# Layer norm 1 turned by DMA transposes, x loads on ScalarE's queue, V in groups of 512 columns, residual kept in spent V rows

**Profile.** The page is one execution under the profiler, slowest core; times in us unless marked ns, Lnnn a source line. Parts: engine busy times, 40 slices in busy tenths (PEclk is TensorE's granted clock), DMA queues, the critical chain, the costliest instruction groups (busy, mean ns, idle before and its releaser), DMA issues.

```text
span 2206.3 us, 27786 instructions; the slowest of 8 cores (2186.8 to 2206.3 us)
## 1 busy us (share of the span) xinstructions
PE 2142.3 (97%) x10976; PEld 1058.7 (48%) x10976; DVE 595.6 (27%) x953; ACT 352.9 (16%) x610; POOL 150.4 (7%) x288
## 2 busy tenths in 40 slices
PE   4999999999999799899999999999999999999999
PEld 2545656565565344344444444444444444444444
DVE  4533565656566555100000000000000001010101
ACT  2322333333433200000000000000000000000000
POOL 1000000000000100000000000000000000000000
PEclk9999999999999899999999999999999999999999
DMA  9423696887767979744444444444444365556551
GB/s 227 156 58 59 101 122 104 124 107 108 104 103 130 166 137 186 137 77 77 77 77 77 77 77 77 77 77 76 77 76 77 68 123 119 110 109 120 118 109 63
DMA packets 223327, 228.41 MB, mean 104 GB/s; under 512 B 174432, under 2 KB 174560, under 8 KB 220640
## 3 DMA queue, kind: packets, MB, share of 16 engines
q0 software_dynamic: 40896, 142.62, 39.1%
q1 hardware_dynamic: 182304, 84.01, 20.1%
HBM read 302.09 MB, written 16.78 MB: 145 GB/s over the span
## 4 chain that ended last, share of the span: by engine, by line
PE 91%; DMA 4%; SPq 4%; DVE 1%; issue 0%; DVEq 0%
PE psA L524 10%; PE psA L518 10%; PE psA L510 10%; PE psW L356 10%; PE psW L510 5%; PE psW L524 5%; PE psB L524 5%; PE psW L518 5%; PE psB L510 5%; PE psW L346 5%; PE psB L518 5%; PE psW L368 5%; PE psA L318 3%; PE psW L407 3%; SPq L846 2%; PE psA L389 2%
## 5 line engine op out<-in xcount | busy, mean ns | idle before, releaser
L524 PE MATMUL psA<-wd,hidden 128*128 128x512 bf16 x1024 | 253.6, 379 | 0.0
L510 PE MATMUL psA<-h,wg 128*128 128x512 bf16 x1024 | 231.5, 379 | 1.2 <-DMA wg<-wg_t 1.2
L518 PE MATMUL psA<-h,wu 128*128 128x512 bf16 x1024 | 231.5, 379 | 0.0
L356 PE MATMUL psW<-h,wk 128*128 128x512 bf16 x1024 | 230.3, 379 | 0.0
L510 PEld LDWEIGHTS psA<-h,wg 128*128 128x128 bf16 x1024 | 100.3, 98 | 122.1 <-issue 1.7
L518 PEld LDWEIGHTS psA<-h,wu 128*128 128x128 bf16 x1024 | 100.4, 98 | 120.7
L524 PEld LDWEIGHTS psA<-wd,hidden 128*128 128x128 bf16 x1024 | 100.2, 98 | 120.8
L356 PEld LDWEIGHTS psW<-h,wk 128*128 128x128 bf16 x1024 | 100.2, 98 | 117.4
L706 DVE TENSOR_TENSOR hidden<-silu,psA 128x512 bf16<-128x512 bf16 x64 | 43.9, 688 | 394.5 <-PE psA L518 385.9
L524 PE MATMUL psW<-wd,hidden 128*128 128x512 bf16 x512 | 143.1, 379 | 0.0
L524 PE MATMUL psB<-wd,hidden 128*128 128x512 bf16 x512 | 143.1, 379 | 0.0
(11 more groups left out here) (95 smaller groups left out, 1790.8 us busy)
## 6 DMA issues: line engine op xcount, KB each, us to landing
wg<-wg_t POOLq DMA_DIRECT2D x64, 512.0 KB, 5.2
wu<-wu_t POOLq DMA_DIRECT2D x64, 512.0 KB, 5.2
wd<-wd_t POOLq DMA_DIRECT2D x64, 512.0 KB, 5.3
xt<-xkv SPq DMA_DIRECT2D x16, 1024.0 KB, 6.2
wq<-wq_t POOLq DMA_DIRECT2D x16, 512.0 KB, 7.8
wk<-wk_t POOLq DMA_DIRECT2D x16, 512.0 KB, 7.8
xr<-xkv POOLq DMA_DIRECT2D x16, 512.0 KB, 9.1
x2r<-x2s SPq DMA_DIRECT2D x32, 256.0 KB, 7.0
```

The source lines that it names most:

```text
L356: mm = pe.matmul(bank(k, b), sb["wk"][:, cc, :], h1[:, cc, c * 512:(c + 1) * 512], start=(cc == 0), stop=(cc == NKT - 1))
L510: mm = pe.matmul(bank(k, 2 * (f % 4)), sb["wg%d" % (hc % 3)][:, c, :], sb["h2"][:, c, hf * 512:(hf + 1) * 512], start=(c == 0), stop=(c == ...
L518: mm = pe.matmul(bank(k, 2 * (f % 4) + 1), sb["wu%d" % (hc % 3)][:, c, :], sb["h2"][:, c, hf * 512:(hf + 1) * 512], start=(c == 0), stop=( ...
L524: return pe.matmul(bank(k, tt), sb["hidden"][:, hc, tt * 128:(tt + 1) * 128], sb["wd%d" % (w % 8)][:, hc % 4, :], start=(hc == 0), stop=(h ...
```

**Starting point.**

| what | value |
|---|---|
| time, median of 3 | 2214.05 us (2211.37 to 2295.92) |
| the profiled execution's own time | 2207.7 us |
| span of the profiled core (3) | 2206.3 us; cores 2186.8 to 2206.3 |
| PE busy | 2142.3 us (97%) |
| DMA engines' share, GB/s, 20 to 30 us | 1.04, 233 |
| DMA engines' share, GB/s, 60 to 100 us | 0.42, 146 |
| first TensorE matmul | 19.69 us |
| first x tile's statistics start (VectorE) | 6.62 us |
| first q matmul (V of heads 0 to 7 done) | 163.73 us |
| queue q1 (SyncE's) | 84.01 MB, 20.1% of 16 engines' span |
| x tile load | 1024 KB each, 16 of them |
| granted clock, 760 to 780 us | 0.61 |

**Reference program.**

```python
def _layernorm(x, axis=-1, eps=1e-5):
    m = jnp.mean(x, axis=axis, keepdims=True)
    v = jnp.var(x, axis=axis, keepdims=True)
    return (x - m) / jnp.sqrt(v + eps)
...
    # x: [4, 2048, 2048]; 16 heads of 128; causal; hidden 8192
    x = x + _L0_attn_ref(_layernorm(x, axis=-1), L0_attn_wq, L0_attn_wk, L0_attn_wv, L0_attn_wo)
    x = x + _L0_ffn_ref(_layernorm(x, axis=-1), L0_ffn_w_gate, L0_ffn_w_up, L0_ffn_w_down)
    return x
```

**Patch.** Layer norm 1 is turned by a DMA transpose per tile on SyncE's queue, out of four `htm` buffers, straight into `h1`; `eye`, the turning matmuls and ScalarE's copies go. The x loads move to ScalarE's queue, with five buffers. The V weights of heads 0 to 3 come in two halves of 256 columns, and the first three tiles take the first half and then the second; heads 4 to 7 begin at tile 7 instead of 4. V of heads 8 to 15 is done in 32 units of one key tile by 512 columns (six ahead of head 0) instead of two key tiles by 256, from one weight buffer in place of two. The residual's second half stays in spent V rows, and both halves are written to `x2s` during the FFN. `wob` is loaded in step with head 15's scores, its second half after the last `p` has landed, and head 15's own P V chunks move later among the projection chunks. The FFN's first weight buffers are moved.

```diff
+    "xt3":    (X0 + 57344, [128, D], F32),
+    "xt4":    (V0 + 57344, [128, D], F32),
+    "htm0":   (V0 + 40960, [128, D], BF16),
+    "htm1":   (V0 + 45056, [128, D], BF16),
+    "htm2":   (V0 + 49152, [128, D], BF16),
+    "htm3":   (V0 + 53248, [128, D], BF16),
+
+    "wvb":    (X0, [128, NKT, 512], BF16),
...
-    def turn(n, groups):
-        for g in groups:
-            at = 4 * n + g
-            if g == 0:
-                pe.wait_ge(k.v_norm, n + 1)
-            if at >= 2:
-                pe.wait_ge(k.a_t, at - 1)
-            for i in range(4):
-                c = 4 * g + i
-                mm = pe.matmul(bank(k, 6 + g % 2, i * 128, (i + 1) * 128),
-                               sb["htm%d" % (n % 2)][:, c * 128:(c + 1) * 128], eye[:, :],
-                               start=True, stop=True)
-            mm.then_inc(k.p_t, 1)
+    def turned(t):
+        pe.wait_ge(k.d_h1[t % 4], 16 * (t // 4 + 1))
+
+    def v_pair(t, p):
+
+        if p == 0:
+            turned(t)
+        for c in range(NKT):
+            if t == 0 and c % 8 == 0:
+                pe.wait_ge(k.d_wva[2 * p + c // 8], 16)
+            mm = pe.matmul(bank(k, t, 256 * p, 256 * p + 256), h1[:, c, t * 128:(t + 1) * 128],
+                           sb["wva0"][:, c, 256 * p:256 * p + 256], start=(c == 0), stop=(c == NKT - 1))
+        if p == 1:
+            mm.then_inc(k.p_va[0], 1)
 
     def v_tile(t, g):
-        pe.wait_ge(k.a_t, 4 * t + 4)
-        if t >= 3:
-            pe.wait_ge(k.a_va if g == 0 else k.v_va, t - 2)
+        turned(t)
+        if t >= 4:
+            pe.wait_ge(k.a_va if g == 0 else k.v_va, t - 3)
         for c in range(NKT):
-            if t == 0 and c % 4 == 0:
-                pe.wait_ge(k.d_wva[4 * g + c // 4], 16)
-            mm = pe.matmul(bank(k, 3 * g + t % 3), h1[:, c, t * 128:(t + 1) * 128],
+            if g == 1 and t == 0 and c % 4 == 0:
+                pe.wait_ge(k.d_wva[4 + c // 4], 16)
+            mm = pe.matmul(bank(k, t % 4 if g == 0 else 4 + (t + 2) % 4), h1[:, c, t * 128:(t + 1) * 128],
                            sb["wva%d" % g][:, c, :], start=(c == 0), stop=(c == NKT - 1))
         mm.then_inc(k.p_va[g], 1)
 
-    pe.wait_ge(k.d_eye, 16)
-    for n in range(NKT):
-        turn(n, (0, 1))
-        if n >= 1:
-            v_tile(n - 1, 0)
-        turn(n, (2, 3))
-        if n >= 4:
-            v_tile(n - 4, 1)
-    v_tile(15, 0)
-    for t in range(12, 16):
+    for n in range(3):
+        v_pair(n, 0)
+    for n in range(3):
+        v_pair(n, 1)
+    for n in range(3, NKT):
+        v_tile(n, 0)
+        if n >= 7:
+            v_tile(n - 7, 1)
+    for t in range(9, NKT):
...
+        t = u % 16
+        for cc in range(NKT):
+            if t == 0 and cc % 4 == 0:
+                pe.wait_ge(k.d_wvb[cc // 4], 16 * (u // 16 + 1))
+            mm = pe.matmul(bank(k, b), h1[:, cc, t * 128:(t + 1) * 128], sb["wvb"][:, cc, :],
...
+    for u in range(6):
+        v_unit(u)
...
-    wo_a(7)
-    wo_a(8)
+    for m in range(7, 11):
+        wo_a(m)
     pv_chunk(15, 0)
-    wo_a(9)
-    wo_a(10)
+    for m in range(11, 14):
+        wo_a(m)
     pv_chunk(15, 1)
-    for m in range(11, 16):
-        wo_a(m)
+    wo_a(14)
+    wo_a(15)
...
+    stats(0)
+    norm(0)
+    stats(1)
+    for n in range(1, NKT):
+        if n + 1 < NKT:
+            stats(n + 1)
+        norm(n)
+        if n >= 9:
+            v_tile_copy(n - 9)
...
+    def x_load(n):
+        if n >= 5:
+            act.wait_ge(k.v_norm, n - 4)
+        act.dma_start(out=sb["xt%d" % (n % 5)][:, :],
+                      in_=k.xkv[n * 128:(n + 1) * 128, :]).then_inc(k.d_x[n % 5], 16)
...
-            sp.wait_ge(k.v_norm, n - 2)
-        sp.dma_start(out=sb["xt%d" % (n % 3)][:, :],
-                     in_=k.xkv[n * 128:(n + 1) * 128, :]).then_inc(k.d_x[n % 3], 16)
-        if n == 0:
-            sp.dma_start(out=sb["eye"][:, :], in_=k.eye[:, :]).then_inc(k.d_eye, 16)
-        if n == 2:
-            sp.dma_start(out=sb["mask"][:, :], in_=k.msk[:, :]).then_inc(k.d_msk, 16)
+        sp.wait_ge(k.v_norm, n + 1)
+        sp.dma_start_transpose(out=sb["h1"][:, :, n * 128:(n + 1) * 128],
+                               in_=sb["htm%d" % (n % 4)][:, :]).then_inc(k.d_h1[n % 4], 16)
...
-        rows = slice(pos * 128, (pos + 1) * 128)
-        sp.wait_ge(k.v_add, 4 * pos + 4)
-        sp.dma_start(out=k.x2s[rows, 0:1024], in_=sb["x2a"][:, pos, :]).then_inc(k.d_spa, 16)
-        sp.dma_start(out=k.x2s[rows, 1024:2048], in_=sb["x2b%d" % (pos % 3)][:, :]).then_inc(k.d_spb[pos % 3], 16)
         sp.wait_ge(k.v_n2, 2 * pos + 2)
         sp.dma_start_transpose(out=sb["h2"][:, :, pos * 128:(pos + 1) * 128],
                                in_=sb["h2tm%d" % (pos % 2)][:, :]).then_inc(k.d_h2[pos], 16)
+
+
+    for pos in range(NQ):
+        rows = slice(pos * 128, (pos + 1) * 128)
+        sp.wait_ge(k.p_u, 2 * pos + 6)
+        sp.dma_start(out=k.x2s[rows, 0:1024], in_=sb["x2a"][:, pos, :]).then_inc(k.d_spa, 16)
+    for pos in range(NQ):
+        rows = slice(pos * 128, (pos + 1) * 128)
+        sp.wait_ge(k.p_u, 2 * pos + 22)
+        sp.dma_start(out=k.x2s[rows, 1024:2048], in_=sb["x2b"][:, 2 * pos:2 * pos + 2, 0:512]).then_inc(k.d_spb, 16)
...
+    for p in range(2):
+        for cc in range(2):
+            pool.dma_start(out=sb["wva0"][:, 8 * cc:8 * cc + 8, 256 * p:256 * p + 256],
+                           in_=k.wva[p, cc, :, :, :]).then_inc(k.d_wva[2 * p + cc], 16)
+    pool.wait_ge(k.v_norm, 4)
+    for cc in range(4):
+        pool.dma_start(out=sb["wva1"][:, 4 * cc:4 * cc + 4, :],
+                       in_=k.wvm[cc, :, :, :]).then_inc(k.d_wva[4 + cc], 16)
     pool.dma_start(out=sb["wq"][:, :, :], in_=k.wq[0, :, :, :]).then_inc(k.d_wq, 16)
     pool.dma_start(out=sb["wk"][:, :, :], in_=k.wk[0, :, :, :]).then_inc(k.d_wk, 16)
     pool.wait_ge(k.p_va[0], 16)
-    for pair in range(2):
-        pool.dma_start(out=sb["wv%d" % pair][:, :, :], in_=k.wvp[pair, :, :, :]).then_inc(k.d_wv[pair], 16)
+    wvb_load(0)
...
+        if h == 4:
+            chunk_done(n_v(14))
+            chunk_done(n_v(15))
+            wvb_load(1)
...
+        pool.wait_ge(k.p_s, 8 * 15 + of + 1)
         pool.dma_start(out=sb["wob"][:, of, :], in_=k.wob[of, :, :]).then_inc(k.d_wob, 16)
-    xr_load(3)
-    for of in range(8, 16):
+        if of in (3, 5, 7):
+            xr_load((of + 3) // 2)
+    for i in range(NQ):
+        pool.wait_ge(k.d_pt[i], 16 * NH)
+    xr_load(6)
+    for of in range(8, 12):
         pool.dma_start(out=sb["wob"][:, of, :], in_=k.wob[of, :, :]).then_inc(k.d_wob, 16)
-    for j in range(4, 11):
+    xr_load(7)
+    for of in range(12, 16):
+        pool.dma_start(out=sb["wob"][:, of, :], in_=k.wob[of, :, :]).then_inc(k.d_wob, 16)
+    for j in range(8, 11):
...
-    for j in range(11, 16):
-        xr_load(j)
+    xr_load(11)
+    gate_up(1, True)
+    xr_load(12)
+    gate_up(1, False)
+    xr_load(13)
+    gate_up(2, True)
+    xr_load(14)
+    xr_load(15)
     pool.wait_ge(k.v_add, 24)
-    gate_up(1, False)
-    pool.wait_ge(k.p_wo, 22)
-    gate_up(1, True)
-    pool.wait_ge(k.v_add, 28)
-    gate_up(2, True)
-    pool.wait_ge(k.v_add, 32)
     gate_up(2, False)
```

More of the change, by code:

```diff
@@ L47 @@
 SB = {
-    "eye":    (C0, [128, 128], BF16),
     "mask":   (C0 + 256, [128, 256], BF16),
@@ L79 @@
     "xr2":    (X0 + 12288, [128, 1024], F32),
-    "x2b0":   (X0 + 54784, [128, 1024], F32),
-    "x2b1":   (X0 + 58880, [128, 1024], F32),
-    "x2b2":   (X0 + 62976, [128, 1024], F32),
+    "x2b":    (V0, [128, NH, 1024], F32),
     "h2tm0":  (X0 + 67072, [128, D], BF16),
@@ L88 @@
     "wg0":    (X0 + 49152, [128, NKT, 128], BF16),
-    "wg1":    (X0, [128, NKT, 128], BF16),
-    "wg2":    (X0 + 12288, [128, NKT, 128], BF16),
+    "wg1":    (X0 + 54784, [128, NKT, 128], BF16),
+    "wg2":    (X0 + 62976, [128, NKT, 128], BF16),
     "wu0":    (X0 + 75264, [128, NKT, 128], BF16),
[L92 to L96, removed]
+    "wu1":    (X0 + 58880, [128, NKT, 128], BF16),
+    "wu2":    (X0 + 8192, [128, NKT, 128], BF16),
+    "silu":   (X0, [128, 4, 512], BF16),
+    "wd0":    (X0 + 4096, [128, 4, 512], BF16),
+    "wd1":    (X0 + 12288, [128, 4, 512], BF16),
     "wd2":    (X0 + 67072, [128, 4, 512], BF16),
@@ L111 @@
 }
-C_EPS, C_ST, C_MV, C_LN, C_RS, C_MX, C_SM, C_RC = 0, 2, 50, 54, 56, 60, 68, 76
+C_EPS, C_ST, C_MV, C_LN, C_RS, C_MX, C_SM, C_RC, C_WARM = 0, 2, 50, 54, 56, 60, 68, 76, 84
 FF_ORDER = [(0, 0), (1, 0), (2, 0), (0, 1), (1, 1), (2, 1)]
@@ L117, with chunk_table @@
 FF_AT = {x: f for f, x in enumerate(FF_ORDER)}
-def it_base(h):
-    return 7 if h == 0 else 10 * h + 5
-def n_k(h, c):
[L126 to L130, removed]
+V_FIRST = 6
+V_IN = {}
+for _h in range(14):
+    for _i in range(2):
+        if (_h, _i) not in ((5, 0), (13, 1)):
+            V_IN[_h, _i] = V_FIRST + len(V_IN)
+def chunk_table():
+    order = [("q", 0, 0), ("q", 0, 1)] + [("k", 0, c) for c in range(3)] + [("v", u) for u in range(V_FIRST)]
+    for h in range(NH):
```

(191 more changed lines are left out.)

1 line of the change is left out of this document (removed).

**Outcome.** Slower: a run takes 2.0% more time than it did.

The changed kernel takes 2251.82 us (median of 4, 2251.02 to 2257.78) against 2211.37 us for the kernel before in the same series (2208.10 to 2214.05): ratio 1.0196, 95% interval 1.0174 to 1.0218. It is slower by some 40 us.

The account below looks back on a forecast made before the run. TensorE was taken to bound the kernel, idle 64.0 of 2206.3 us. The sum 2214 - 14 (turn to FFN) - 11 (end of attention) - 1 (V groups) + 3 (opening) = 2191 was taken as 2190 us, range 2163 to 2216.

Parts of the forecast that it names:

- 3 us lost: Opening: V of heads 0 to 7 ends near 170 us against 167 before, nothing gained and 3 us lost.
- fair turns: Opening: 16 transposes join 16 x loads on full DMA engines, 7 to 8 us per tile for load and transpose.
- the sum: Whole kernel: 2214 - 14 (turn to FFN) - 11 (end of attention) - 1 (V groups) + 3 (opening) = 2191 us.
- the losing case: Opening: sixteen transposes each hold the queue 8 to 15 us, stretching it some 40 us; time near 2228 us.
- 26 us of gains elsewhere: Behind the opening: 14 us at the turn to the FFN, 11 at the end of attention, 1 from V groups.
- The turn to the FFN: Before the FFN: deferred stores and early weights return most of the 9.1 and 3.8 us waits and slow-clock time, about 14 us.
- The end of attention: Head 15's turned scores, 13.3 us wait: two more projection chunks ahead and paced weight loads give about 11 us back.
- The wider V groups: V matmuls in attention: wider groups are worth about 1 us.

**Why the prediction was wrong.**

**The main cause.** Turning layer norm 1 by DMA put TensorE's input behind the loads of x and of the V weights, on DMA engines that these already filled. The opening ran to 206.4 us in place of 163.7, or +42.7 us, where the two profiled slowest cores differ by 42.9 in all; the later stages cancel (+14.4, +1.8, -16.1). With the kernel before's opening put into the changed kernel, the time was 2210.1 us, ratio 1.0003. With the change whole but 11 of the 16 x loads left out, the first q matmul was back at 166.5 to 169.0 us and the ratio 0.9995. So it is not the transposes alone, nor the new order of TensorE's work, that costs: it is their meeting with the loads. Even with those loads out, TensorE stood 52.3 us for its first three turned tiles, about what the kernel before spends on waits and identity matmuls together (30.9 + 21.3 us), so the turn by DMA gained nothing in this stage.

**The step that failed.** The prediction had the engines serve a load and a transpose for each tile in turn, 7 to 8 us per tile, and the V of heads 0 to 7 done at 170 us: "3 us lost". It was 42.7. (It took the kernel before to end this V at 167 us; there the first q matmul, right behind it, comes at 163.7, so by its own 170 the loss was 6.) The size of a transpose was not much at fault: 3 to 4 us of all engines were estimated, and three transposes with nothing beside them took 2.7 each. What failed is the assumption of fair turns, in which each tile's transpose gets through right behind its load. From 12 to 35 us the x queue had 80.6% of the engines and the transposes 5.9%; from 35 to 70 us the weights had 86.7% and the transposes 32.6% (shares of several queues overlap). Tile 0's transpose held SyncE's queue for 22.8 us, with the next ones behind it, and landed after 31.2 us, where one alone lands in 4.3. When tile 5 reached TensorE at 110 us, 14 tiles of x had been issued for loading and all V weights of heads 0 to 7 were in. So the loads came through first, and TensorE had 96 of its 123 us of V work (the four groups of that stage) still ahead. It did it almost without waiting, but it could not get back what it had stood idle.

The second part of the miss, about 26 us, is the stretch from the first q matmul to the projection's end: the sum took 12 us off it, and it grew by 14.4 (below).

**A warning that was in reach.** The prediction named the losing case, transposes that hold SyncE's queue for 8 to 15 us each under contention and stretch the opening by some 40 us. It put this at 2228 us, outside its range of 2163 to 2216. The stretch was 42.7 us, but that the sizes agree is luck: three of the sixteen held the queue for 22.4 to 23.7 us each, and the last nine for 1.7 to 6.7. And 2228 us still counted on 26 us of gains elsewhere, which did not come. The kernel before had hinted at it: its transposes ahead of the FFN took a median of 15.4 us to land beside the residual's stores (in the changed kernel, with these moved away, 4.6). The opening, with its DMA engines at 1.04 of their time from 20 to 30 us, was full already.

**Could order alone have saved it?** Not in the three ways tried. Letting ScalarE do its copies of V two tiles later, so that they no longer hold its loads back, gave 2249.2 and 2250.8 us. Three first loads in place of five brought tile 0 forward from 44 to 28 us and lost more behind it (ratio to the kernel before 1.0266). Holding every x load behind the turned tiles, with ScalarE's copies later too, gave 1.0186. Each moved the wait from one place to another. In the last of these TensorE stood 29.8 us for a tile that was turned beside the weight loads alone. Whether a better order exists was not settled, nor how the loss is split between weights and x from 28 to 70 us; no run held the weights back.

**The turn to the FFN: right.** About 14 us were expected back from deferred stores and early weights; from the first gate matmul to the end it is 16.1 us shorter, and the waits of 9.1 us for an up weight and 3.8 for h2 are gone. Which of the two edits did it was not tried.

**The end of attention: wrong.** About 11 us were expected back from the wait for head 15's turned scores. That wait went, but TensorE now waits 9.1 us for a residual add: VectorE stood 12.4 us for its load of x, issued at 807 us and used at 828. Then 5.7 us for the second projection weights, whose last half is issued only when the scores have landed, at 832 us. With the old opening put back, the waits behind the opening sum to 25.0 us, against 27.9 us in the kernel before: the gain of one handover was spent on new waits.

**The wider V groups: right for the matmuls, not for the whole.** About 1 us was expected, and the matmuls are busy for 114.9 us against 116.8. But a wait of 11.2 us for turned scores appeared at 423 us, in the middle of attention, while the second 2 MB of these V weights, issued in one go at 407 us, take 12 to 22 us to land. From 420 to 440 us the granted clock was 0.74 as well. Core 3, where the same loads landed in 8 to 15 us, waited 0.9 us there, its clock was 1.00, and its later waits were shorter too. From the first q matmul to the end it took 2017.7 us, where core 1 took 2042.8, and the same core 3 took 2042.6 in the kernel before (whose cores took 2021.9 to 2042.6). So where the new waits stayed short, a gain of the forecast's size was left on this core; on the slowest core they took it back. That the wait at 423 us comes from these loads is argued: with the old opening put back they are issued at 365 to 368 us, all eight cores wait there (6.9 to 11.6 us), and the kernel before has no such wait; no run loaded them in parts.

The Trainium skill says in "DMA: Bandwidth & Descriptors", section "Queues, rings and completion order", that each DMA engine takes its queues in turn packet by packet, a packet being typically 9 to 17 descriptors. The counts of this case agree with it in part, though no run shows whether the profile's packets are those of the Trainium skill: 892, 921 and 705 packets of three queues from 12 to 35 us, but 2104 of transposes beside 670 of weights from 62 to 86 us of the run with every x load held, and x loads in packets of a quarter of the size did not bring tile 0 forward. The Trainium skill's "Advanced Engine Details and Errata", section "X-Bar Transpose (TRN2)", calls transposing DMAs as fast as regular ones. Here the measurement differs: 1.57 MB in 41.2% of 20 us is 190 GB/s of engine time, while the x loads moved 6.51 MB in 80.6% of 23 us, or 351 GB/s of engine time.

**What to carry to other kernels.**

Moving a turn from TensorE to DMA trades TensorE time (21.3 us here) for a place in a queue, so cost it in the stage where it will run: a transpose that lands in 4.3 us on idle DMA engines took 25 to 31 us on full ones (a median and the longest). Look at the DMA share of that stage before the change, and ask which transfer TensorE waits for and what may be served ahead of it. Three changes of order did not help here; taking 11 MB of loads out of the stage did. And watch what a merged load does elsewhere: the gains behind the opening were lost on the slowest core to waits that the kernel before did not have.

**What was not expected of the hardware.**

The share of a queue that issues small packets can be far below its share of the packets: the transposes had 705 of 2519 packets from 12 to 35 us (28%), with 5.9% of the engines' time. Beside weight loads alone their packets took 0.12 us of an engine each, against 0.021 us with nothing beside them (worked out from shares and counts of the queues). And x loads in 2 KB packets moved 3.95 MB in a stretch in which loads in 8 KB packets moved 6.51, with the engines full in both, while the weight loads beside them went from 0.46 to 1.10 MB.
